# A four-stage kernel: sixteen narrow output projections, a later place for additions and scaling, and a rearranged state-space stage

## The chip, the cores and the metric

The kernel runs on one core of a Trainium2 chip. The time is device microseconds of one execution; a profiled execution, taken by the hardware profiler, has a span and a trace. Engines are named as in the profile: PE is TensorE (matrix products), PEld its weight loads, DVE is VectorE, ACT is ScalarE, POOL is GpSimd, SP is SyncE. PEclk is the granted clock of TensorE as a share of 2.4 GHz (0.50 is 1.2 GHz).

## The reference

`x` has four batches of 512 rows and 512 columns. Four layers follow each other, each on the result of the one before, with `x` added where the layer is residual:

```
# 1 state space, per batch, 512 channels e, 16 states n
u     = silu(conv(in_proj @ ctx))
delta = softplus(dt_proj @ (x_proj @ u)[:16] + bias)
state = state * exp(delta * A) + delta * u * B_t     # along 512 steps
y     = (sum_n(state * C_t) + D * u) * silu(z)
# 2 experts: router, ternary weights with one mask for each of 32 experts
# 3 cross attention, 32 heads of 16, rotary positions
q, k, v = x Wq, ctx Wkv
o   = softmax(q k^T / sqrt(16)) v
x   = x + o Wout + bout
# 4 gated feed-forward with 4-bit weights (1408 wide)
```

## The kernel before

Each layer is a stage with engine programs written by hand; the order of work on each engine is the order of the program, and engines wait for each other on semaphores. All activations stay in on-chip memory (SBUF), matrix products land in PSUM banks of 512 numbers per partition. In the profiled execution the state-space stage ends at about 500 us, the experts at 690, attention at 1322, the feed-forward at the end.

**State space (`stage_ssm`).** One pass handles two of the four channel tiles (W = 2) and one of 16 states, so a batch has 32 passes (j = 0 to 31) in two halves of 16. In a pass GpSimd multiplies `du` by B (line 372, `dBu`), ScalarE makes `dA` (line 336), VectorE runs two scans (line 473), and the product with C (`hC`) is made by VectorE for the first channel tile (line 428) and by GpSimd for the second (line 379). In a "whole" pass VectorE makes both products; that is each eighth pass (FULL = 8), each fourth one in the last batch (FULL_LAST = 4). TensorE adds the 16 products of a half into PSUM (`psY`, line 267, one pass four records). At the start of the next half VectorE multiplies the sum by the gate (`gate_y`, line 438), TensorE turns it back and VectorE adds it to X (`add_results`, line 446); TensorE then starts the new half with the `skip` product (line 246).

Beside these passes the next batch is prepared: 32 convolution matmuls (line 202, two records each) into the two PSUM banks of `psI`, spread over j = 0 to 19; `gate_u` and `gate_z` on ScalarE at j = 8, 13, 18, 22; `project_states` at 21; `project_steps` for channel tiles 0 and 1 at 23 and for 2 and 3 at 25. The softplus is split: ScalarE writes |v| to `acc` and Relu(v) to `delta` (`split_step`), then `soften` makes log(1 + exp(-|v|)) in `acc`, and `add_delta` on VectorE (line 402) adds the two: for the first half at j = 27 of the batch before, for the second half at j = 8 of its own batch. One pass later `weigh_u` (line 408) makes `du`.

**Attention.** One batch after the other. The scores of a batch are made twice: first as rows, to find each row's maximum, then as columns, with the maxima subtracted by a second matmul, for the exponentials. A batch has 8 groups of 4 heads (NG = 8), a group 4 steps, and a step 4 row scores (`score`, line 1236, into one bank) with a `tensor_reduce` on VectorE for each (line 1628). The row scores run 6 steps (LEAD = 6) ahead of the column scores (lines 1259, 1262), exponentials (line 1453) and value products (line 1272), so steps s = -6 to -1 of a batch hold row scores alone. When a group's 16 maxima are done, `keep_maxima` on VectorE writes their negative as two halves of 16 bits (lines 1524, 1525), and TensorE transposes them (line 1242). When a group's values are complete, TensorE turns the results (line 1280), and `normalise` on VectorE takes reciprocals of the row sums (line 1509) and multiplies (line 1512) into `late_heads`.

Row scores, transposed maxima, turned results and the pieces of the output projection share a ring of three PSUM banks (`att_ring`); `ring_order` writes down whose turn it is, and a claim waits for the reader of the item three places back. The projection of a batch's heads through `Wout` runs in the attention of the next batch: 4 "turn" pieces (transposes, line 1216) and 8 "out" pieces (line 1224), each 128 rows by 256 columns. `piece_at` puts 4 turns and 5 outs in the lead steps, two out pieces in s = 0 and one in s = 1. VectorE adds an out piece to X (`add_projection`, line 1500) right after the maximum of the score that precedes it. The bias `bout` is added by GpSimd (line 1661) at the start of a batch.

Of the kernel before, what the change touches and what calls it, by code (L numbers as in the profile page):

```python
# [79 lines left out]
def stage_ssm(nc, X, ident, scratch, ins):  # L80
# [9 lines left out]
    FULL, FULL_LAST = 8, 4  # L90
    LAST = TOTAL - PER
    STEP = 5
    with ExitStack() as ctx:
# [77 lines left out]
        with nc.Block() as block:  # L171
# [20 lines left out]
            def _(pe):  # L192
                def convolve(nb, m):
# [3 lines left out]
                    if i == 0:  # L197
                        if e >= 2:
                            pe.wait_ge(u_done, DT * nb + e - 1)
                        elif nb >= 1:  # L200
                            pe.wait_ge(relu_done, DT * nb)
# [11 lines left out]
                def project_steps(nb, e):  # L213
                    pe.wait_ge(xdbl_sb, nb + 1)
                    if e >= 2:
                        pe.wait_ge(relu_done, DT * nb + e - 1)
# [20 lines left out]
                for g, b, hh, n in passes():  # L237
# [9 lines left out]
                    if b + 1 < B:  # L247
                        if j == 0:
# [3 lines left out]
                        for m in range(DT * DC * CK):  # L252
                            if j == m // (DC * CK) * STEP + m % (DC * CK) * STEP // (DC * CK):
                                convolve(b + 1, m)
                        if j == 21:
                            project_states(b + 1)
                        if j == 23 or j == 25:
                            project_steps(b + 1, j - 23)
                            project_steps(b + 1, j - 22)
# [11 lines left out]
            def _(act):  # L271
# [24 lines left out]
                def split_step(nb, e):  # L296
                    act.wait_ge(dtp, DT * nb + e + 1)
                    nc.scalar.activation(acc[:, e, :], psI[:, e % 2, :], ACT.Abs, bias=par[:, e, DC + 1:DC + 2]).then_inc(abs_done, 1)
                    nc.scalar.activation(delta[:, nb % 2, e, :], psI[:, e % 2, :], ACT.Relu, bias=par[:, e, DC + 1:DC + 2]).then_inc(relu_done, 1)  # L299
# [24 lines left out]
                for g, b, hh, n in passes():  # L324
# [18 lines left out]
                    if j == 5:  # L343
# [4 lines left out]
                    if b + 1 < B:  # L348
                        if j in (8, 13, 18, 22):
                            e = (8, 13, 18, 22).index(j)  # L350
# [44 lines left out]
            def _(dve):  # L395
                chain = Tally(dve, own)

                def add_delta(nb, hh):
                    dve.wait_ge(l_done, steps(nb, hh))
                    dve.wait_ge(relu_done, DT * nb + (hh + 1) * W)  # L400
                    part = delta[:, nb % 2, hh * W:(hh + 1) * W, :]
                    nc.vector.tensor_tensor(part, part, acc[:, hh * W:(hh + 1) * W, :], ALU.add).then_inc(delta_done, 1)
# [61 lines left out]
                for g, b, hh, n in passes():  # L464
# [16 lines left out]
                    if b == 0 and j == 4:  # L481
# [3 lines left out]
                    if j == 8:  # L485
                        add_delta(b, 1)
                    if j == 9:
# [468 lines left out]
def stage_attention(nc, X, ident, ident16, gate, results, ahead, late, ins):  # L956
# [19 lines left out]
    with ExitStack() as ctx:  # L976
# [53 lines left out]
        WIDE = D // 2  # L1030
        PIECES = (("turn", 0), ("turn", 1), ("out", 0), ("out", 1), ("turn", 2), ("out", 2), ("out", 3), ("turn", 3),
                  ("out", 4), ("out", 5), ("out", 6), ("out", 7))
# [13 lines left out]
        def piece_at(s, n, ob):  # L1046

            slot = (s + LEAD) * 2 + n // 2
            if ob is None or n % 2 == 0 or slot % 4 == 3 or slot // 4 * 3 + slot % 4 >= len(PIECES):
                return None  # L1050
            return PIECES[slot // 4 * 3 + slot % 4]
# [30 lines left out]
        def batch(b, ob, run):  # L1082
# [100 lines left out]
            def on_tensor(pe):  # L1183
# [26 lines left out]
                def project_out(kind, n):  # L1210
# [7 lines left out]
                    else:  # L1218
                        t, w = divmod(n, 2)
# [18 lines left out]
                def turn_maxima(g):  # L1238
                    pe.wait_ge(nm_done, g + 1)
# [227 lines left out]
            def on_vector(dve, chain):  # L1467
# [27 lines left out]
                def add_projection(n):  # L1495
                    t, w = divmod(n, 2)
# [17 lines left out]

                def keep_maxima(m):
                    dve.wait_ge(maxed, (m + 1) * G * NT)
                    if first and m == 0:
                        dve.wait_ge(consts, 4)
                    if m >= 3:
                        dve.wait_ge(nm_turned, m - 2)  # L1520
                    elif b and m == 0:
                        dve.wait_ge(prev["nm_turned"], NG)
                    nm_hi, nm_lo = (nm[:, m % 3].rearrange("p t (j x) -> p t j x", j=G)[:, :, :, x] for x in range(2))
                    chain.link(nc.vector.tensor_scalar(nm_hi, mx[:, m % 3], -1.0, None, ALU.mult))
                    nc.vector.scalar_tensor_tensor(out=nm_lo, in0=mx[:, m % 3], scalar=-1.0, in1=nm_hi,
                                                   op0=ALU.mult, op1=ALU.subtract).then_inc(nm_done, 1)
# [93 lines left out]
                if b:  # L1620
                    dve.wait_ge(prev["nm_done"], NG)
                for s, (g, kt), (m, mk) in steps():
                    for n in range(NT):
                        if m < NG:
                            i = (m * NT + mk) * NT + n
                            j, qt = slot_of(mk, n)
                            dve.wait_ge(scored, i + 1)
# [540 lines left out]
```

## Time and profile before

| | us |
|---|---|
| runs | 1684.6, 1687.27, 1692.52 |
| median | 1687.27 |
| profiled execution, its own time | 1687.02 |
| its span | 1685.2 |
| PE busy | 1476.6 (88%) |
| VectorE busy | 1364.7 (81%) |
| ScalarE busy | 931.3 (55%) |
| GpSimd busy | 660.0 (39%) |

Busy shares are means over four stages with different limits; a stage has to be read for itself, by the busy time of the engines in a window and by the idle time in front of single instructions. A row of the timeline may stand for several instructions of one kind in a row (x4); its duration runs from the first start to the last end, and neighbouring instructions overlap a little. The bracket at the end of a row gives how long the engine had been idle before it, and which instruction's end released it.

### The profile page before, as it was taken

How to read it: one execution, taken by the hardware profiler on the slowest of the kernel's cores; microseconds unless marked ns; L12 is line 12 of the kernel's file. 1: busy time of each engine (PE TensorE's matmuls, PEld its weight loads, DVE VectorE, ACT ScalarE, POOL GpSimd, SP SyncE). 2: the span in 40 equal slices, each digit the busy share in tenths (PEclk: the TensorE clock that was granted, in tenths of full speed). 3: DMA queues.
4: the chain of work that ended last, by engine and by line, in shares of the span. 5: the costliest groups of instructions: out<-in, count | busy, mean ns of one | idle time of the engine just before them, and what ended most of it. 6: DMA issues, size and time to landing. Idle time of an engine off the chain costs nothing. (4 is left out here: it accounts for less than half of the span.)

```text
span 1685.2 us, 20370 instructions
## 1 busy us (share of the span) xinstructions
PE 1476.6 (88%) x6524; PEld 612.2 (36%) x6524; DVE 1364.7 (81%) x2010; ACT 931.3 (55%) x1237; POOL 660.0 (39%) x442
## 2 busy tenths in 40 slices
PE   5898998997664887889989998999899888999998
PEld 1332433432223432433344334333433333343433
DVE  6999989989998975899877976897689499666654
ACT  3756566575336100557665765576467544556554
POOL 2999999999981613200010010000000133344333
PEclk8899998998897899879999999999999999999999
DMA  7455555455549983410001000100100400000000
GB/s 254 115 148 150 137 154 147 137 155 154 152 98 244 239 171 112 169 48 1 1 1 47 2 1 8 28 1 1 35 1 2 104 1 1 25 1 25 1 25 26
DMA packets 65256, 131.50 MB, mean 78 GB/s; under 512 B 11377, under 2 KB 11377, under 8 KB 64385
## 3 DMA queue, kind: packets, MB, share of 16 engines
q1 hardware_dynamic: 53104, 104.07, 21.6%
q0 software_dynamic: 7168, 25.17, 6.5%
q10 hardware_dynamic: 4880, 0.95, 0.3%
q8 instruction: 56, 0.92, 0.2%
q14 instruction: 48, 0.39, 0.1%
HBM read 134.11 MB, written 12.85 MB: 87 GB/s over the span
## 5 line engine op out<-in xcount | busy, mean ns | idle before, releaser
L1628 DVE TENSOR_REDUCE att_mx<-att_ring 128x1 f32<-128x512 f32 x512 | 322.2, 683 | 40.7 <-PE att_ring L1236 35.2
L372 POOL TENSOR_TENSOR ssm_dBu<-ssm_du,ssm_BC 128x1024 f32<-128x1024 f32 x128 | 304.6, 2386 | 17.4 <-DVE ssm_du L408 17.4
L1453 ACT ACTIVATE att_Pr<-att_psT 128x1024 f32<-128x1024 f32 x256 | 249.0, 1023 | 87.1 <-PE att_psT L1262 83.9
L267 PE MATMUL ssm_psY<-ssm_hC,ident 128*128 128x512 f32 x512 | 255.3, 629 | 35.9 <-POOL ssm_hC L379 18.4
L336 ACT ACTIVATE ssm_dA<-ssm_delta,ssm_negA 128x512 f32<-128x512 f32 x256 | 165.3, 682 | 165.4 <-DVE ssm_hC L428 164.0
L1819 POOL TENSOR_TENSOR mlp_both<-mlp_first,mlp_third 128x512 f32<-128x512 f32 x88 | 126.6, 1439 | 219.6 <-ACT mlp_first L1939 102.3
L2053 DVE SCALAR_TENSOR_TENSOR mlp_first<-mlp_psQ,mlp_s_gu,mlp_first 128x512 f32<-128x512 f32 x176 | 131.6, 748 | 98.5 <-ACT mlp_first L1939 88.3
L473 DVE TENSOR_TENSOR_SCAN ssm_dA<-ssm_dA,ssm_dBu 128x512 f32<-128x512 f32 x148 | 178.3, 1217 | 17.1 <-ACT ssm_dA L336 13.7
L1236 PE MATMUL att_ring<-att_KT,att_QT 64*128 64x512 f16 x512 | 167.2, 390 | 12.6 <-DVE att_mx L1628 5.1
L267 PEld LDWEIGHTS ssm_psY<-ssm_hC,ident 128*128 128x128 f32 x512 | 96.1, 198 | 186.2 <-issue 91.1
L1872 PE MATMUL mlp_psD<-mlp_Wd,mlp_hT 128*128 128x512 f32 x352 | 160.2, 599 | 2.9 <-DVE X L2000 2.9
L1859 PE MATMUL mlp_psQ<-mlp_xh,late_Vgu 128*128 128x512 f16 x352 | 135.4, 385 | 16.0 <-DVE mlp_first L2053 13.2
L379 POOL TENSOR_TENSOR ssm_hC<-ssm_dBu,ssm_BC 128x512 f32<-128x512 f32 x108 | 142.6, 1320 | 14.7 <-DVE ssm_dBu L473 13.7
L1661 POOL TENSOR_TENSOR X<-X,late_bout 128x512 f32<-128x512 f32 x12 | 14.9, 1269 | 317.4 <-DVE att_Pr L1473 317.4
L1272 PE MATMUL att_psO<-att_Pr,att_V 128*32 128x512 f32 x1024 | 136.4, 604 | 1.4 <-ACT att_Pr L1453 1.4
L1860 PE MATMUL mlp_psQ<-mlp_xl,late_Vgu 128*128 128x512 f16 x352 | 135.0, 384 | 0.0
L473 DVE TENSOR_TENSOR_SCAN ssm_dBu<-ssm_dA,ssm_dBu 128x512 f32<-128x512 f32 x108 | 128.8, 1193 | 0.0
L1259 PE MATMUL att_psT<-att_QT,att_KT 64*128 64x512 f16 x512 | 124.6, 381 | 0.7
L1262 PE MATMUL att_psT<-att_nmT,att_pick 64*128 64x512 f16 x512 | 123.6, 378 | 0.0
L1810 POOL MEMSET mlp_eps<- 128x1 f32 x1 | 0.1, 103 | 311.0 <-POOLq L67 311.0
L1939 ACT ACTIVATE mlp_first<-mlp_psQ,mlp_s_gu 128x512 f32<-128x512 f32 x88 | 60.3, 686 | 102.4 <-PE mlp_psQ L1860 102.0
L202 PE MATMUL ssm_psI<-ssm_ctxP,ssm_w_tap 128*128 128x512 f32 x192 | 97.8, 623 | 6.5 <-ACT ssm_delta L299 6.5
(286 smaller groups left out, 2291.6 us busy)
## 6 DMA issues: line engine op xcount, KB each, us to landing
ssm_BC<-bc_rows SPq DMA_DIRECT2D x128, 512.0 KB, 4.8
moe_W<-in_masksT POOLq DMA_DIRECT2D x32, 512.0 KB, 9.1
late_words<-in_gate_upT SPq DMA_DIRECT2D x32, 176.0 KB, 3.9
X<-in_x SPq DMA_DIRECT2D x4, 1024.0 KB, 10.9
rows<-moe_XP SPq DMA_DIRECT2D x4, 1024.0 KB, 16.0
out_x<-X SPq DMA_DIRECT2D x3, 1024.0 KB, 4.3
mlp_Wd<-in_downT SPq DMA_DIRECT2D x8, 352.0 KB, 9.7
ssm_ctxP<-in_ctxT SPq DMA_DIRECT2D x4, 512.0 KB, 12.3
```

The costliest lines, as they stand in the source:

```text
L267: nc.tensor.matmul(psY[:, w, :], ident[:], hC[:, w, g % RC, :], start=False, stop=(n == DS - 1)).then_inc(summed, 1)
L336: nc.scalar.activation(dA[:, q % RA, :], delta[:, b % 2, e, :], ACT.Exp, scale=negA[:, e, n:n + 1]).then_inc(dA_done, 1)
L372: nc.gpsimd.tensor_tensor(dBu[:, g % RB], du[:, b % 2, hh * W:(hh + 1) * W, :], BC[:, g % RING, 0, :].unsqueeze(1).broadcast_to([P, W, S]) ...
L379: nc.gpsimd.tensor_tensor(hC[:, 1, g % RC, :], dBu[:, g % RB, 1, :], BC[:, g % RING, 1, :], ALU.mult).then_inc(hC_done[1], 1)
L473: nc.vector.tensor_tensor_scan(h, dA[:, q % RA, :], dBu[:, g % RB, w, :], 0.0, ALU.mult, ALU.add).then_inc(h_done, 1)
L1236: nc.tensor.matmul(out, QT[rows, pair, qt * P:(qt + 1) * P], KT[rows, pair, :], start=True, stop=True).then_inc(scored, 1)
L1272: mm = nc.tensor.matmul(psO[32 * j:32 * j + 32, :], V[:, kt, HV * (g * G + j):HV * (g * G + j) + 32], Pr[:, (i + j // 2) % NP_, j % 2, :], ...
L1453: nc.scalar.activation(Pr[:, i % NP_], psT[:, i % 2], ACT.Exp).then_inc(exp_done, 1)
L1628: nc.vector.tensor_reduce(mx[:, m % 3, qt, row_order(j)], bank(("score", i)), AX.X, ALU.max).then_inc(maxed, 1)
L1859: nc.tensor.matmul(psQ[:, g, :], Vgu[:, g, cols], xh[:, b % 2, g, :], start=True, stop=False)
L1860: nc.tensor.matmul(psQ[:, g, :], Vgu[:, g, cols], xl[:, b % 2, g, :], start=False, stop=True).then_inc(grp, 1)
L1872: mm = nc.tensor.matmul(psD[:, t, :], hT[:, J % HT, t * P:(t + 1) * P], Wd[:, j, :], start=(j == 0), stop=(j == JT - 1))
```

## The change

In the state-space stage: whole passes come each fourth time in every batch. The Relu of `split_step` is written in place in PSUM (`psI`) and `add_delta` reads it there, writing `delta`; `add_delta` of the second half stands at j = 4, `weigh_u` at 6, `soften` at 3. Because `psI` is now in use until then, the first convolution waits for the second `add_delta` of the running batch and the 32 convolution matmuls go over j = 4 to 19, two in each pass; `gate_u` and `gate_z` stand at j = 11, 15, 19, 22, and `project_steps` 2 and 3 at j = 28, after the first half's `add_delta`. In batch 0 a reciprocal moves from j = 4 to 5.

In attention: the out pieces are 128 columns wide and there are 16 of them. The 4 turns and 8 outs take the 12 places of the lead steps, two in each step; the other 8 outs go one into each of the steps s = 0 to 7. An out piece is added one maximum later than before. `normalise` stands after the first maximum of the next step (kt = 2) where row scores are still running, else at its old place. The maxima are reduced with a negative sign, and GpSimd splits them (`tensor_copy`, `tensor_tensor` subtract) after its bias additions.

```diff
-    FULL, FULL_LAST = 8, 4
+    FULL, FULL_LAST = 4, 4
-    STEP = 5
+    BEGIN, STEP = 4, 4
@@ convolve
-                            pe.wait_ge(relu_done, DT * nb)
+                            pe.wait_ge(delta_done, HALVES * nb)
@@ project_steps
-                        pe.wait_ge(relu_done, DT * nb + e - 1)
+                        pe.wait_ge(delta_done, steps(nb, 0))
@@ order on TensorE
-                            if j == m // (DC * CK) * STEP + m % (DC * CK) * STEP // (DC * CK):
+                            if j == BEGIN + m // (DC * CK) * STEP + m % (DC * CK) * STEP // (DC * CK):
-                        if j == 23 or j == 25:
-                            project_steps(b + 1, j - 23)
-                            project_steps(b + 1, j - 22)
+                        if j == 23 or j == 28:
+                            for e in range(0 if j == 23 else W, W if j == 23 else DT):
+                                project_steps(b + 1, e)
@@ split_step
-                    nc.scalar.activation(delta[:, nb % 2, e, :], psI[:, e % 2, :], ACT.Relu, bias=par[:, e, DC + 1:DC + 2]).then_inc(relu_done, 1)
+                    act.wait_ge(abs_done, DT * nb + e + 1)
+                    nc.scalar.activation(psI[:, e % 2, :], psI[:, e % 2, :], ACT.Relu, bias=par[:, e, DC + 1:DC + 2]).then_inc(relu_done, 1)
@@ order on ScalarE
-                    if j == 5:
+                    if j == 3:
                         soften(b, 1)
-                        if j in (8, 13, 18, 22):
+                        if j in (11, 15, 19, 22):
@@ add_delta
-                    part = delta[:, nb % 2, hh * W:(hh + 1) * W, :]
-                    nc.vector.tensor_tensor(part, part, acc[:, hh * W:(hh + 1) * W, :], ALU.add).then_inc(delta_done, 1)
+                    part = slice(hh * W, (hh + 1) * W)
+                    nc.vector.tensor_tensor(delta[:, nb % 2, part, :], psI[:], acc[:, part, :], ALU.add).then_inc(delta_done, 1)
@@ order on VectorE
-                    if b == 0 and j == 4:
+                    if b == 0 and j == 5:
-                    if j == 8:
+                    if j == 4:
                         add_delta(b, 1)
-                    if j == 9:
+                    if j == 6:
                         weigh_u(b, 1)
@@ attention: pieces
-        WIDE = D // 2
-        PIECES = (("turn", 0), ("turn", 1), ("out", 0), ("out", 1), ("turn", 2), ("out", 2), ("out", 3), ("turn", 3),
-                  ("out", 4), ("out", 5), ("out", 6), ("out", 7))
+        WIDE = D // NT
+        PIECES = (*(("turn", t) for t in range(NT)), *(("out", n) for n in range(NT * NT)))
+        DOUBLE = 2 * LEAD
@@ piece_at
-            if ob is None or n % 2 == 0 or slot % 4 == 3 or slot // 4 * 3 + slot % 4 >= len(PIECES):
+            if ob is None or n % 2 == 0 or slot < 0:
                 return None
-            return PIECES[slot // 4 * 3 + slot % 4]
+            if slot >= DOUBLE:
+                slot = DOUBLE + (slot - DOUBLE) // 2 if n == 1 else len(PIECES)
+            return PIECES[slot] if slot < len(PIECES) else None
@@ turn_maxima
-                    pe.wait_ge(nm_done, g + 1)
+                    pe.wait_ge(nm_done, 2 * (g + 1))
@@ order on VectorE, in the loop over steps and scores
+                            if m >= 3 and mk == 0 and n == 0:
+                                dve.wait_ge(nm_done, 2 * (m - 2))
                             dve.wait_ge(scored, i + 1)
-                            nc.vector.tensor_reduce(mx[:, m % 3, qt, row_order(j)], bank(("score", i)), AX.X, ALU.max).then_inc(maxed, 1)
-                        piece = piece_at(s, n, ob)
+                            nc.vector.tensor_reduce(mx[:, m % 3, qt, row_order(j)], bank(("score", i)), AX.X, ALU.max, negate=True).then_inc(maxed, 1)
+                        piece = piece_at(*((s, n - 1) if n else (s - 1, NT - 1)), ob)
                         if piece and piece[0] == "out":
                             add_projection(piece[1])
-                    if mk == NT - 1 and m < NG:
-                        keep_maxima(m)
-                    if kt == 1 and g >= 1:
+                        if n == 0 and kt == 2 and g >= 1 and m < NG:
+                            normalise(g - 1)
+                    if kt == 1 and g >= 1 and s + 1 + LEAD >= STEPS:
                         normalise(g - 1)
@@ order on GpSimd, after the bias additions
+                for m in range(NG):
+                    nm_hi, nm_lo = (nm[:, m % 3].rearrange("p t (j x) -> p t j x", j=G)[:, :, :, x] for x in range(2))
+                    pool.wait_ge(maxed, (m + 1) * G * NT)
...
+                    nc.gpsimd.tensor_copy(nm_hi, mx[:, m % 3]).then_inc(nm_done, 1)
+                    pool.wait_ge(nm_done, 2 * m + 1)
+                    nc.gpsimd.tensor_tensor(nm_lo, mx[:, m % 3], nm_hi, ALU.subtract).then_inc(nm_done, 1)
```

## Rows read from the trace of the kernel before

**Rows 1.** Windows, state space: PE, PEld, DVE, ACT, POOL busy; PEclk; DMA.

```profile
159.75:275.75 116.00, 104.27 (x233) 42.82 (x232) 109.72 (x113) 71.38 (x98) 111.45 (x61) 0.94 0.52 146
...
391.75:498.50 106.75, 78.43 (x157) 28.97 (x156) 104.35 (x115) 46.66 (x70) 102.40 (x55) 0.90 0.54 143
```

**Rows 2.** Timeline of VectorE, second batch: start, duration, instruction, idle before.

```profile
189.44 5.80 DVE L402 TENSOR_TENSOR ssm_delta<-ssm_delta,ssm_acc 128x1024 f32<-128x1024 f32 x1
...
222.34 1.29 DVE L438 TENSOR_TENSOR ssm_yo<-ssm_psY,ssm_zs 128x512 f32<-128x512 f32 x2 [1.41 <-PE ssm_psY L267]
...
244.64 2.35 DVE L473 TENSOR_TENSOR_SCAN ssm_dA<-ssm_dA,ssm_dBu 128x512 f32<-128x512 f32 x2 [2.86 <-ACT ssm_dA L336]
```

**Rows 3.** Timeline of TensorE in the same batch.

```profile
196.78 1.88 PE L202 MATMUL ssm_psI<-ssm_ctxP,ssm_w_tap 128*128 128x512 f32 x4
198.50 1.88 PE L267 MATMUL ssm_psY<-ssm_hC,ident 128*128 128x512 f32 x4
...
230.32 2.17 PE L202 MATMUL ssm_psI<-ssm_ctxP,ssm_w_tap 128*128 128x512 f32 x4
```

**Rows 4.** Line 402: its instructions (min/median/max), and its group (busy, mean).

```profile
L402 DVE TENSOR_TENSOR ssm_delta<-ssm_delta,ssm_acc x8: 1224/2456/7582, 38.0 to 421.5; 128x1024 f32<-128x1024 f32 x8
...
L402 DVE TENSOR_TENSOR ssm_delta<-ssm_delta,ssm_acc 128x1024 f32<-128x1024 f32 x8 | 30.1, 3762 | 2.2 <-ACT ssm_acc L306 2.2
```

**Rows 5.** Windows, attention: a lead, steps 0 to 7, a steady group.

```profile
875.00:898.62 23.62, 19.26 (x101) 11.58 (x101) 16.23 (x30) 9.03 (x10) 0.00 (x0) 1.00 0.31 72
898.62:926.68 28.06, 27.53 (x189) 11.08 (x191) 22.97 (x42) 17.23 (x19) 0.00 (x0) 1.00 0.03 11
...
921.26:933.07 11.81, 11.62 (x92) 3.78 (x88) 10.96 (x22) 8.84 (x10) 0.00 (x0) 1.00 0.01 1
```

**Rows 6.** Timeline of a steady step of attention, TensorE and VectorE.

```profile
931.58 0.39 PE L1236 MATMUL att_ring<-att_KT,att_QT 64*128 64x512 f16 x1
...
932.00 0.69 DVE L1628 TENSOR_REDUCE att_mx<-att_ring 128x1 f32<-128x512 f32 x1
...
932.49 0.39 PE L1236 MATMUL att_ring<-att_KT,att_QT 64*128 64x512 f16 x1
...
933.07 0.25 DVE L1509 RECIPROCAL att_rec<-att_ring 128x16 f32<-128x16 f32 x1
...
933.35 0.42 DVE L1512 TENSOR_TENSOR late_heads<-att_ring,att_rec 128x256 f32<-128x256 f32 x1
...
933.92 0.37 PE L1236 MATMUL att_ring<-att_KT,att_QT 64*128 64x512 f16 x1 [0.18 <-DVE late_heads L1512]
...
935.54 0.40 PE L1242 MATMUL att_ring<-ident,att_nm 128*128 128x128 f16 x4
```

**Rows 7.** Who waited for line 1512: us, times.

```profile
  PE att_ring L1236: 3.8, 20
```

**Rows 8.** Timeline of a lead, TensorE and VectorE.

```profile
879.82 1.99 PE L1224 MATMUL att_ring<-late_Wout,late_xo 128*128 128x256 f32 x8 [0.36 <-ACT late_xo L1383]
881.75 0.39 PE L1236 MATMUL att_ring<-att_KT,att_QT 64*128 64x512 f16 x2
...
883.60 1.99 PE L1224 MATMUL att_ring<-late_Wout,late_xo 128*128 128x256 f32 x8
...
881.92 0.42 DVE L1500 TENSOR_TENSOR X<-X,att_ring 128x256 f32<-128x256 f32 x1 [1.14 <-PE att_ring L1224]
882.26 2.48 DVE L1628 TENSOR_REDUCE att_mx<-att_ring 128x1 f32<-128x512 f32 x4
```

**Rows 9.** The page's groups: GpSimd's bias additions.

```profile
L1661 POOL TENSOR_TENSOR X<-X,late_bout 128x512 f32<-128x512 f32 x12 | 14.9, 1269 | 317.4 <-DVE att_Pr L1473 317.4
```

**Rows 10.** Timeline of eight narrow records elsewhere; weight loads of line 1224.

```profile
516.41 0.98 PE L900 MATMUL moe_psO<-moe_stack,moe_XST 128*128 128x32 f32 x8
...
L1224 PEld LDWEIGHTS att_ring<-late_Wout,late_xo x192: 186/190/191, 879.8 to 1228.1; 128*128 128x128 f32 x192
```

**Rows 11.** Window in the first batch's lead of attention.

```profile
730.00:742.00 12.00, 11.20 (x31) 3.15 (x31) 11.76 (x21) 2.58 (x3) 0.00 (x0) 0.50 0.42 102
```

More of the change, by code:

```diff
@@ L247, in _ @@
                     if b + 1 < B:
-                        if j == 0:
+                        if j == BEGIN:
                             pe.wait_ge(ctx_in[b + 1], 16)
@@ L348, in _ @@
                     if b + 1 < B:
-                        if j in (8, 13, 18, 22):
-                            e = (8, 13, 18, 22).index(j)
+                        if j in (11, 15, 19, 22):
+                            e = (11, 15, 19, 22).index(j)
                             gate_u(b + 1, e)
@@ L1218, in project_out @@
                     else:
-                        t, w = divmod(n, 2)
+                        t, w = divmod(n, NT)
                         if b == 1 and n == 0:
@@ L1495, in add_projection @@
                 def add_projection(n):
-                    t, w = divmod(n, 2)
+                    t, w = divmod(n, NT)
                     cols = slice(w * WIDE, (w + 1) * WIDE)
@@ L1513, in normalise @@
                                             rec[:].unsqueeze(3).broadcast_to([P, NT, G, HD]), ALU.mult).then_inc(o_done, 1)
[L1515 to L1526, printed above, removed]
                 def row_stats(g):
@@ L1620, in on_vector @@
                 if b:
-                    dve.wait_ge(prev["nm_done"], NG)
+                    dve.wait_ge(prev["nm_done"], 2 * NG)
                 for s, (g, kt), (m, mk) in steps():
@@ L1661, in on_gpsimd @@
                     nc.gpsimd.tensor_tensor(X4[:, ob, t, :], X4[:, ob, t, :], bout[:], ALU.add).then_inc(biased, 1)
+                if first:
+                    pool.wait_ge(consts, 8)
+                else:
+                    pool.wait_ge(biased, NT)
+                    pool.wait_ge(prev["nm_done"], 2 * NG)
+                for m in range(NG):
+                    nm_hi, nm_lo = (nm[:, m % 3].rearrange("p t (j x) -> p t j x", j=G)[:, :, :, x] for x in range(2))
+                    pool.wait_ge(maxed, (m + 1) * G * NT)
+                    if m >= 3:
+                        pool.wait_ge(nm_turned, m - 2)
+                    elif b and m == 0:
+                        pool.wait_ge(prev["nm_turned"], NG)
+                    if m >= 1:
+                        pool.wait_ge(nm_done, 2 * m)
+                    nc.gpsimd.tensor_copy(nm_hi, mx[:, m % 3]).then_inc(nm_done, 1)
+                    pool.wait_ge(nm_done, 2 * m + 1)
+                    nc.gpsimd.tensor_tensor(nm_lo, mx[:, m % 3], nm_hi, ALU.subtract).then_inc(nm_done, 1)
             return project, (on_sync, on_tensor, on_scalar, on_vector, on_gpsimd)
```

## The prediction, as put on record before the result

> **What bounds the kernel now.** I started with the chain of work that ended last. It lies in the last stage, which the change doesn't touch, so it says nothing about the two stages that are edited. What binds those must be read stage by stage: first the windows (busy time of each engine in each batch), then the timeline of single engines inside a window, with the idle time in front of an instruction and who ended it.
>
> In the windows of the first stage the reader should compare two batches. A batch with a successor takes 116.00 us, and VectorE (109.72) and GpSimd (111.45) are both nearly full, while TensorE is busy for 104.27 at a granted clock of 0.94 [rows 1]. The last batch, which already runs with a whole pass every fourth time and has no convolution beside it, takes 106.75 us with VectorE at 104.35. So about 107 is what VectorE and GpSimd alone would need, and the rest of the 116 comes from elsewhere. The timeline shows where [rows 2]: VectorE waits 1.41 us for TensorE's sums before the gate of a half (222.34), and 2.86 us for ScalarE before the scan at 244.64; ScalarE there waits for the convolution. TensorE's own timeline is without a gap between: four records take 1.72 us from start to start, be they convolution or sums [rows 3]. So in the first half of a batch TensorE is the late one, although it isn't the busiest on average. The other visible loss is the addition at line 402: 1.22 us alone, 7.58 us at worst, 30.1 for the eight of them [rows 4], 5.80 in the batch read here [rows 2].
>
> In attention the steady group of four steps is plain: 11.81 us, of which TensorE is busy 11.62 at full clock [rows 5]. Only one wait is left in it, TensorE on `late_heads`, 0.18 us each time, 20 times, 3.8 us in all [rows 6, 7]. VectorE has 10.96 of 11.81. So what delays the `late_heads` product there delays the end; what VectorE is merely relieved of gains at most those 0.18. In the lead steps of batches 1 to 3 no engine is full (TensorE 19.26 of 23.62, VectorE 16.23 [rows 5]): this is a chain that goes round through a ring of three banks, from a piece to its addition to the next claim.
>
> **First stage, part by part.** *Whole passes every fourth time instead of every eighth, batches 0 to 2:* 12 products more on VectorE, 12 fewer on GpSimd. Both come to the pace of the last batch, about 107 [rows 1]. *Addition out of PSUM, four passes earlier:* its duration should fall to about 1.2, the price alone [rows 4]. The eight take 30.1, less 8 x 1.22, or 20 us of VectorE. That is the upper bound of this edit; the lower bound is nothing, if VectorE waits for TensorE afterwards anyway. The Trainium skill, "SBUF — State Buffer", section "Who interferes with whom", says that a VectorE instruction with two inputs in SBUF contends with a GpSimd instruction that reads SBUF, that the first one holds the shared ports for its whole duration, and that one with at most one input in SBUF doesn't contend. By that rule the whole 20 us would come off VectorE, and the stage would be shorter by up to that; the trace agrees as to the 7.58 us row, but it doesn't show that VectorE is the path.
>
> *What is late next.* The Relu now stays in PSUM in the banks that the convolution needs, so the first convolution of the next batch waits for the second addition, after pass 4 instead of at pass 0. Before, pass 8's addition began 29.69 us after its batch (189.44 against 159.75 [rows 2]); nine passes with the gate and the results (1.2 each) took that, so a pass 3.0, five and those two 17.2 and the addition 1.2: convolution from 18.4. From there TensorE does two convolution matmuls and a pass of sums per pass, 1.72 + 1.72 = 3.43 us [rows 3], through pass 15: 18.4 + 12 x 3.43 = 59.5, where it was 222.34 - 159.75 = 62.6. VectorE, now at a pace near 3.2, is there at about 56, and waits nearly 4 us instead of 1.41. Second half: the gate to the next convolution took 222.34 to 230.32, 8.0 us [rows 2, 3], so 67.6; four more passes at 3.43 less the last sums, 79.9; ScalarE and scan 23 at 83.6, where it was 244.64 - 159.75 = 84.9. From scan 23 to the end of the batch the work was 31.1 (275.75 - 244.64) and is the same within 0.3 (two products more, one addition shorter). A batch takes about 115 instead of 116. The earlier weighting of u (pass 6 instead of 9) and softplus (pass 3 instead of 5) lie in front of the 4 us wait and cost nothing while that wait is there; without it they could cost VectorE some 4 us a batch if the weighting, which still reads two SBUF operands, takes over the long stall. Steps 2 and 3 of the projection, from pass 25 to 28, run beside sums of only 1.72 per pass: nothing. Batch 3 saves on one addition, of about the median length (2.46 - 1.22), some 1.2. Stage: 3 x (-1) - 1.2 = **-4**, bounds -20 (VectorE and GpSimd set the pace) and +6 (TensorE's clock is low when the convolution begins, as at 230.32, where four records took 2.17 instead of 1.88 [rows 3]).
>
> **Attention, part by part.** *Normalising after the first maximum of the next step.* Before: reciprocal at 933.07, product 933.35 to 933.77, TensorE at 933.92 [rows 6]; ahead of the reciprocal lie the two operations that keep the maxima, 932.69 to 933.07. After: VectorE first reduces the score that starts at 932.49. A score reaches its maximum 0.42 after its start (931.58 to 932.00), a maximum takes 0.60 from start to start (2.48 for four [rows 8]): reciprocal at 932.49 + 0.42 + 0.60 = 933.51, product 933.79 to 934.21, TensorE 934.36. That is +0.44 each. Nothing hides it, since the third score claims the bank of the results. 20 of them: 5 per batch, **+8.8**, and the move of the maxima to GpSimd, by itself worth at most 20 x 0.18 = 3.6, is contained in it. The latency of GpSimd's two operations has cover: 2.8 us from a group's last maximum (932.69) to TensorE's transposes (935.54 [rows 6]). They queue behind the bias additions (1.27 us, 4 per batch [rows 9]), which wait for an event before the scores, so I cost them at nothing; 5 us per batch if not.
>
> *Narrow pieces.* A wide piece keeps TensorE 1.93 us (879.82 to 881.75 [rows 8]), eight records. By length a record of 256 takes 0.24 and one of 512 0.43, so one of 128 about 0.15: 1.18 a piece. Bounds: 0.98, the row of eight records of 32 [rows 10], and 8 x 0.19 = 1.52, if weight loads [rows 10] don't overlap. I take 1.1, between the row of 32 and the slope. 16 x 1.1 = 17.6 instead of 8 x 1.93 = 15.4.
>
> *Lead steps.* A piece claims the bank of the piece two ahead in the ring's turn, which its addition must free. The addition now follows the maximum of the score behind it: score to maximum 0.42, maximum 0.60, addition some 0.30 (0.42 for twice the width), to TensorE 0.12, piece 1.1, less 0.06 of overlap: 2.47 us per piece. With wide pieces the loop took 881.81 to 883.60 from a piece's end to the next one's start, 1.79, with two maxima and the addition between [rows 8]. Now all four turns go first, so the first piece starts at about 882.6 instead of 879.8; seven more at 2.47 end at 899.9; with the last piece and half a cycle the first steady score is at 901.5, before at 898.62: **+2.9** a batch (+1.9 with 0.98 per piece, +6 with 1.52).
>
> *Steady steps 0 to 7.* They took 28.06 with three wide pieces [rows 5], 28.06 - 3 x 1.93 = 22.3 without. After: 22.3 + 8 x 1.1 + one normalising of 0.44, and a guess of 0.2 per step for the claim of a bank behind a later addition, half of the 0.42 from a score to its maximum: 33.1, **+5** a batch (bounds +3 and +8.5).
>
> Sum: batch 0 5 x 0.44 = +2; batches 1 to 3 each 2.9 + 5 + 4 x 0.44 = 9.7, together +29; first stage -4: **+27**, on the profiled execution's 1687.02 (span 1685.2), which is 0.25 under the median, so **1714**.
>
> **The rivals.**
> *Not slower: TensorE isn't the path of the first stage.* Place: the gate before pass 16 and scan 23. Price: batches 0 to 2 fall to the last batch's pace, 106.75 - 1.2, plus the next batch's first addition (1.2) and weighting (some 2), 108.8 instead of 115, three times -6.2: 1695, and with the low ends of attention (1 and 2 less in each of three batches) 1686. It decides when a pass of sums and two convolution matmuls takes TensorE under 3.2 us. For it: the long rows of line 402 go, and with them what VectorE loses there. Against it: TensorE's records have no gap there and it is busy 104 of 116.
> *TensorE's clock falls in the lead steps.* In batch 0's lead, where TensorE did only scores at VectorE's pace, the granted clock was 0.50, the level of 1.2 GHz [rows 11]. After the change TensorE works about 18 of 26.5 us in the leads of batches 1 to 3. If it falls, a piece takes about 2.2 and a cycle 3.6: seven cycles, 8 a batch, +24: 1738. Against it: 19.26 of 23.62 held 1.00.
> *Weight loads bound the narrow pieces* (1.52): 3.1 in the leads and 8 x 0.42 in the steps, 6.5 a batch, +19: 1733. Against it: eight records of 32 with loads of the same size fit into 0.98.
> *The later addition and normalising don't land on the path,* because VectorE's queue drains ahead: of attention only the 2.2 us of longer pieces a batch and the turns' place, some +11 instead of +31, remain: 1694.
>
> **How the numbers follow.** Forecast 0.48 (own range 1704 to 1723), first rival 0.17, clock 0.13, weight loads 0.10, no cost of the deferrals 0.12. About 0.5%, 8.4 us, is what a measurement of this kernel can tell from no change: faster means under 1679, slower above 1695.7. The first and the last rival lie at that upper bound; together they give 1694 - 19 = 1675, which is where "faster" has its 0.08; 0.14 of the two stays within 0.5%, 0.07 lies above. Slower: 0.48 + 0.13 + 0.10 + 0.07 = 0.78. The range leaves out the two low rivals together and the far end of the clock's: 1690 to 1735.
>
> **What would show it.** In the steady group of four steps the window should be 12.25 instead of 11.81, with TensorE's wait on `late_heads` near 0.62. The eight narrow pieces of a lead should follow at about 2.5 us, and steps 0 to 7 take about 33. In the first stage the rows of line 402 should all be near 1.2, batches 0 to 2 near 115, with 4 us of idle time on TensorE's sums before the gate. I am wrong if a batch there is under 112, if the granted clock of the leads is under 0.9, or if the steady group is no longer than before.

## The result and the profile after

| | before | after |
|---|---|---|
| median, us | 1687.72 | 1740.73 |
| range of the runs | 1684.6 to 1692.52 | 1732.58 to 1742.18 |
| profiled execution, its span | 1687.02, 1685.2 | 1740.87, 1739.1 |

The ratio is 1.0302 (95%: 1.0261 to 1.0342): slower by 53 us, where the forecast was +27 and the range ended at 1735. The sign was right, the size was half. The last stage is untouched, so the comparison goes stage by stage, from one mark to the same mark (the first row score of each batch).

| stretch | before | after | difference | forecast |
|---|---|---|---|---|
| state space, to VectorE's last addition to X | 499.98 | 499.01 | -1.0 | -4 |
| from there to attention's first score | 223.4 | 224.7 | +1.3 | 0 |
| attention, batch 0 | 151.6 | 154.7 | +3.1 | +2 |
| batch 1 | 160.8 | 178.0 | +17.2 | +9.7 |
| batch 2 | 160.9 | 172.2 | +11.3 | +9.7 |
| batch 3 and what follows | 488.5 | 510.5 | +22.0 | +9.7 |

Three batches that do the same work became longer by 17, 11 and 22 us. The windows over the first 26.44 us of the three leads (columns as in [rows 5]; that is the whole lead in batch 2, while the leads of batches 1 and 3 went on to 31.1 and 36.4 us), and over the steps 0 to 7 of batch 2, show what tells them apart:

```profile
878.37:904.81 26.44, 18.79 (x111) 12.65 (x111) 15.44 (x28) 9.13 (x10) 0.52 (x2) 0.83 0.30 75
1056.33:1082.77 26.44, 17.81 (x125) 12.00 (x125) 16.93 (x31) 7.85 (x9) 0.52 (x2) 1.00 0.24 56
1228.52:1254.96 26.44, 20.00 (x94) 13.30 (x94) 13.59 (x25) 7.25 (x8) 0.53 (x2) 0.60 0.24 56
1082.77:1117.35 34.58, 31.56 (x230) 14.68 (x229) 22.51 (x42) 18.17 (x19) 1.04 (x4) 1.00 0.01 1
```

The granted clock, the third column from the right, is 0.83, 1.00 and 0.60, where the same leads before had 1.00 [rows 5]. Only batch 2 ran at full clock, and it is the batch whose +11.3 is near the forecast. In batch 1 the clock was at its low level, 0.50 (1.2 GHz), from 17.4 to 34.5 us after the lead's begin, in batch 3 from 5.2 to 39.3:

```profile
895.77:912.87 17.10, 13.97 (x56) 9.93 (x56) 6.64 (x13) 2.90 (x3) 0.00 (x0) 0.50 0.11 31
1233.72:1267.82 34.10, 27.03 (x105) 18.23 (x104) 15.20 (x29) 5.25 (x5) 0.53 (x2) 0.50 0.19 43
```

In batch 3 that is ahead of the first out piece (8.2 us); TensorE's longest idle time in the lead until then was 1.16 us, a wait for ScalarE. TensorE's timeline in the leads, first batch 2 and then batch 3:

```profile
1063.88 1.16 PE L1227 MATMUL att_ring<-late_Wout,late_xo 128*128 128x128 f32 x8
1064.97 0.39 PE L1239 MATMUL att_ring<-att_KT,att_QT 64*128 64x512 f16 x2
1066.34 1.16 PE L1227 MATMUL att_ring<-late_Wout,late_xo 128*128 128x128 f32 x8 [0.97 <-DVE X L1503]
...
1236.74 2.08 PE L1227 MATMUL att_ring<-late_Wout,late_xo 128*128 128x128 f32 x8
1238.75 0.61 PE L1239 MATMUL att_ring<-att_KT,att_QT 64*128 64x512 f16 x2
1240.33 2.08 PE L1227 MATMUL att_ring<-late_Wout,late_xo 128*128 128x128 f32 x8 [0.97 <-DVE X L1503]
```

At full clock the loop is 1066.34 - 1063.88 = 2.46 us long, with 1.09 for the piece; at the low level it is 3.59. In both TensorE is idle for 0.97 us until VectorE's addition (line 1503). In the steady groups the results come 12.32 us apart (1305.57 to 1317.89 in batch 3), before 11.81 [rows 5]. Timeline of TensorE and VectorE there, which answers to [rows 6]:

```profile
1317.89 0.66 PE L1283 MATMUL att_ring<-ident,att_OT 128*128 128x128 f32 x4
1318.48 0.39 PE L1239 MATMUL att_ring<-att_KT,att_QT 64*128 64x512 f16 x1
1318.49 0.60 PE L1262 MATMUL att_psT<-att_QT,att_KT 64*128 64x512 f16 x2
...
1318.98 0.69 DVE L1620 TENSOR_REDUCE att_mx<-att_ring 128x1 f32<-128x512 f32 x1 [0.28 <-PE att_ring L1239]
...
1319.58 0.25 DVE L1512 RECIPROCAL att_rec<-att_ring 128x16 f32<-128x16 f32 x1
1319.87 0.42 DVE L1515 TENSOR_TENSOR late_heads<-att_ring,att_rec 128x256 f32<-128x256 f32 x1
1320.44 0.37 PE L1239 MATMUL att_ring<-att_KT,att_QT 64*128 64x512 f16 x1 [0.70 <-DVE late_heads L1515]
```

VectorE sits idle for 0.28 us in front of the maximum that was put before the reciprocal, and TensorE then waits 0.70 instead of 0.18. In the state-space stage, line 403 (formerly 402) and the waits of VectorE in batch 1, which answer to [rows 4] and [rows 2]:

```profile
L403 DVE TENSOR_TENSOR ssm_delta<-ssm_psI,ssm_acc x8: 1206/1218/1226, 37.7 to 409.5; 128x1024 f32<-128x1024 f32 x8
```

```profile
220.81 1.29 DVE L439 TENSOR_TENSOR ssm_yo<-ssm_psY,ssm_zs 128x512 f32<-128x512 f32 x2 [4.54 <-PE ssm_psY L267]
...
244.83 2.35 DVE L474 TENSOR_TENSOR_SCAN ssm_dA<-ssm_dA,ssm_dBu 128x512 f32<-128x512 f32 x2 [3.98 <-ACT ssm_dA L337]
```

All eight additions take 1.2 us now, so 20 us of VectorE are gone there. The 12 products more took back about 7 of them, and the rest went into two waits: in this batch 4.54 us for TensorE's sums (1.41 before) and 3.98 for ScalarE (2.86 before), in the whole stage 12.3 us (6.1 before) and 22.9 (13.7 before). The stage is 1 us shorter in this pair of executions. In the profiles of the runs below its end, with the changed code, lies between 497.3 and 501.4 us, with the old code between 500.0 and 501.7, so one pair doesn't fix a size this small.

### The profile page after: what moved, and what is told of

Read it like the earlier page. It is cut to its first block and busy times, and to the rows that moved or that the text cites. A ratio compares the mean times of both kernels' runs of the same rounds, so it can differ in the third digit from the quotient of the medians.

```text
span 1739.1 us, 20857 instructions
## 1 busy us (share of the span) xinstructions
PE 1494.3 (86%) x6716; PEld 635.9 (37%) x6716; DVE 1354.0 (78%) x1982; ACT 935.6 (54%) x1237; POOL 666.3 (38%) x494
## 5 line engine op out<-in xcount | busy, mean ns | idle before, releaser
L1620 DVE TENSOR_REDUCE att_mx<-att_ring 128x1 f32<-128x512 f32 x512 | 329.7, 685 | 122.0 <-PE att_ring L1239 118.1
L267 PE MATMUL ssm_psY<-ssm_hC,ident 128*128 128x512 f32 x512 | 247.9, 618 | 37.9 <-POOL ssm_hC L380 19.8
L1668 POOL CAST att_nm<-att_mx 128x16 f16<-128x16 f32 x32 | 8.1, 253 | 635.3 <-DVE att_mx L1620 635.3
L474 DVE TENSOR_TENSOR_SCAN ssm_dA<-ssm_dA,ssm_dBu 128x512 f32<-128x512 f32 x160 | 191.7, 1215 | 25.5 <-ACT ssm_dA L337 22.9
L1239 PE MATMUL att_ring<-att_KT,att_QT 64*128 64x512 f16 x512 | 172.4, 402 | 20.4 <-DVE late_heads L1515 11.9
L380 POOL TENSOR_TENSOR ssm_hC<-ssm_dBu,ssm_BC 128x512 f32<-128x512 f32 x96 | 124.4, 1296 | 31.8 <-DVE ssm_dBu L474 31.1
L474 DVE TENSOR_TENSOR_SCAN ssm_dBu<-ssm_dA,ssm_dBu 128x512 f32<-128x512 f32 x96 | 114.5, 1193 | 0.0
L429 DVE TENSOR_TENSOR ssm_hC<-ssm_dA,ssm_BC 128x512 f32<-128x512 f32 x160 | 103.8, 664 | 0.0
L1239 PEld LDWEIGHTS att_ring<-att_KT,att_QT 64*128 64x128 f16 x512 | 41.9, 94 | 167.1 <-issue 151.0
## 6 DMA issues: line engine op xcount, KB each, us to landing
ssm_ctxP<-in_ctxT SPq DMA_DIRECT2D x4, 512.0 KB, 12.3
```

The costliest lines, as they stand in the source:

```text
L267: nc.tensor.matmul(psY[:, w, :], ident[:], hC[:, w, g % RC, :], start=False, stop=(n == DS - 1)).then_inc(summed, 1)
L474: nc.vector.tensor_tensor_scan(h, dA[:, q % RA, :], dBu[:, g % RB, w, :], 0.0, ALU.mult, ALU.add).then_inc(h_done, 1)
L1239: nc.tensor.matmul(out, QT[rows, pair, qt * P:(qt + 1) * P], KT[rows, pair, :], start=True, stop=True).then_inc(scored, 1)
L1620: nc.vector.tensor_reduce(mx[:, m % 3, qt, row_order(j)], bank(("score", i)), AX.X, ALU.max, negate=True).then_inc(maxed, 1)
```

## The experiments

**The state-space part alone** (the kernel before with every edit of `stage_ssm`):

> The kernel before with the state-space part of the change alone. If the two stages are independent and the trace of after is read rightly (state space ends 0.97 us earlier), 1687 - 1 = 1686, no difference that can be measured, with first halves of a batch near 57 us instead of 60 and second halves near 58 instead of 56. Rival: the state-space part costs something that shows only later (the later start of a transfer or of the experts, where after lost 1.3 us): 1688 to 1690.

1686.34 us, ratio 0.9992 (0.9981 to 1.0004): no difference that can be measured, as expected. So the loss is attention's.

**Normalise back** (the changed kernel):

```diff
-                        if n == 0 and kt == 2 and g >= 1 and m < NG:
-                            normalise(g - 1)
-                    if kt == 1 and g >= 1 and s + 1 + LEAD >= STEPS:
+                    if kt == 1 and g >= 1:
                         normalise(g - 1)
```

> The changed kernel with normalise at its old place, at the end of the step kt = 1. Theory: the wait of TensorE on late_heads, 0.70 us each in 20 places after, is all on the path, and goes to nothing since the maxima are now kept by GpSimd: -20 x 0.70 = -14, 1727. By the step on record (0.44 each, and 0.18 that stays): -9, 1732. Rival: the deferral is off the path, the wait only moves to the next claim: 1741.

1727.87 us, ratio to before 1.0215 (1.0174 to 1.0255), 12.9 less than after. The waits of scores on `late_heads` are gone. The gain is near the theory's 14, but it isn't a clean size: in this profile all three leads had stretches at the low clock (granted clock of their first 26 us 0.59, 0.83 and 0.98), which this edit doesn't touch.

**The addition back** (the changed kernel):

```diff
-                        piece = piece_at(*((s, n - 1) if n else (s - 1, NT - 1)), ob)
+                        piece = piece_at(s, n, ob)
```

> The changed kernel with each out piece added right after the maximum of the score before it, as before. Theory (the later addition makes the loop of the lead 2.45 us instead of some 1.8, and the sparse work lets TensorE's clock fall): seven loops of 0.65 less in three leads, -14, and the granted clock of all three leads stays at 1.00, up to -16 more; 1711 to 1727. Rival (narrow pieces as such make the lead long): the loop stays near 2.4, 1736 to 1741, and the clock still falls in one or two leads.

1703.9 us, ratio to before 1.0085 (1.0055 to 1.0116): 36.8 us less than after, the largest single part, and more than the theory's range. The pieces follow each other every 1.62 us instead of 2.46, and the sixteenth starts 50.9 us after its lead's begin in batch 1, at full clock (58.0 in after's undisturbed batch 2): three times 7 is 21. The clock gives some 11.5 more: low stretches cost 16.6 us after (see below), and here 2.5 in each of two leads, which began at the low level (mean 0.86 over their first 24 us) and were back at 1.00 after 7 us. Of what remains, 3.4 us lie in the last stage of this execution, from the last results to the end (363.8 us instead of 367.2), which no edit touches.

**Useless work in the waits** (the changed kernel, ahead of the claim in `project_out`):

```diff
+                    if kind == "out" and 1 <= n < 2 * NT:
+                        pe.wait_ge(xT_done, NT)
+                        for _ in range(3):
+                            nc.tensor.matmul(psT[:, 0, 0, :], KT[:, 0, 0:P], KT[:, 0, :], start=True, stop=True)
```

> The changed kernel with three useless matmuls (64 columns more of nothing that is read: 128 x 512 in 16 bits, some 0.22 us each) before the claim of out pieces 1 to 7 of each lead, in the time in which TensorE waits for the addition: 63 in all, 14 us of work more. Theory (the granted clock of the leads fell because TensorE worked too little there): clock 1.00 in all three leads, the loop at 2.45 to 2.5 in all of them, time -10 to -16: 1725 to 1731 although work is added. Rival (the clock falls for another reason, or the leads' length isn't due to it): 1741 to 1755.

(The text on record speaks of 64 columns; each of the added matmuls is one of 128 x 512.) 1728.9 us, ratio to before 1.0242 (1.0218 to 1.0267): 11.8 us less than after, with 63 matmuls more. TensorE's timeline in the lead of batch 1, where line 1217 is the added work:

```profile
886.79 1.16 PE L1231 MATMUL att_ring<-late_Wout,late_xo 128*128 128x128 f32 x8 [0.22 <-DVE X L1507]
887.88 0.39 PE L1243 MATMUL att_ring<-att_KT,att_QT 64*128 64x512 f16 x2
888.20 0.82 PE L1217 MATMUL att_psT<-att_KT 128*128 128x512 f16 x3
889.24 1.16 PE L1231 MATMUL att_ring<-late_Wout,late_xo 128*128 128x128 f32 x8 [0.22 <-DVE X L1507]
```

The loop is 2.45 us, the wait for the addition has shrunk from 0.97 to 0.22, and the granted clock of the first 26 us of the three leads is 1.00, 0.87 and 1.00. Filling the wait can't shorten anything but by the clock, and the three leads are 82.9 us long together instead of 94.0. In batch 2 the clock still fell 5.1 us after the lead's begin, but it was back at 12.0 us, behind the first added matmuls (10.8 us), where after had stayed low until 39.3 in batch 3. So the thin work of the loops kept the clock low, and that cost some 12 us in the median. The fall at a lead's begin is another matter: it came before any added work here, and in two of the runs below with wide pieces (GpSimd's maxima alone, and `e7`) in all three leads, for 3.4 and 7 us. No run shows what sets it off.

**Both deferrals back** (the two diffs above together):

> The changed kernel with both deferrals undone: out pieces added after the maximum before them, normalise at the end of the step kt = 1. The narrow pieces, GpSimd's maxima and the state-space part stay. Theory (the deferrals' costs add up): undoing the addition's gave -37 and undoing normalise's -13, together 1741 - 50 = 1691, which leaves some +8 for the narrow pieces less the 4 that GpSimd's maxima are worth. Rival (the two lie behind each other, so that with one gone the other costs nothing): 1700 to 1704.

1687.33 us, ratio 0.9997 (0.9988 to 1.0007): all 53 us are gone. With normalise's 16.6 after the addition's 36.8 the two costs add up; what remains of the change, taken together, is worth nothing. Less the 6.4 that GpSimd's maxima gain by themselves (next run) and the 0.8 of the state-space part, the narrow pieces cost some 7 us: about the 3 x 2.2 of their longer time on TensorE. The traces agree: at full clock a lead takes 20.44 us instead of the 23.61 before, but the steps 0 to 7 take 32.55 instead of the 27.43 of the next run, together +1.95 a batch.

**GpSimd's maxima alone** (the kernel before with that part; on VectorE `keep_maxima` goes, on GpSimd the loop of the change's diff comes):

> The kernel before with one part of the change alone: the maxima reduced with a negative sign and split on GpSimd. Theory (TensorE's only wait in the steady group is the 0.18 us on late_heads, and the 0.38 us of the two VectorE operations stand ahead of it): 20 waits go, -3.6: 1683.5. Rival (something else is late by then, or GpSimd's operations come late for the transposes): 1687 or slower.

1681.3 us, ratio 0.9959 (0.9945 to 0.9972), 6.4 us less, where 3.6 was expected. Nobody waits for `late_heads` any more, and the gain is larger than that wait: in the steady groups the reciprocals come 11.47 us apart (935.99 to 947.46) instead of 11.81, so a group gains 0.34, nearly the 0.38 of the two VectorE operations that went to GpSimd. From the end of its lead a batch is 2.0 us shorter (135.17 instead of 137.16 for batch 1), batch 0 as a whole 1.2. The profiled execution itself took 1686.35 us, since the clock was at 0.50 for 3.4 us in each of its three leads, from 4.8 us after their begin, which made them 1.65 us longer.

**The later addition alone** (the kernel before with the one line of the addition's diff the other way round):

> The kernel before with the later addition alone (wide pieces at their old places, everything else as before). Theory (the later addition lengthens the loop through the ring, whatever the width): the next claim of a bank comes 0.6 to 0.7 later behind five pieces of a lead and little behind the three in the steps, 3 batches: +6 to +12, 1693 to 1699, with the clock at 1.00 since wide pieces keep TensorE busier. Rival (only narrow pieces suffer): 1687.

1706.12 us, ratio 1.0095 (1.0071 to 1.012): +18, more than the theory's range. Timeline of TensorE in a lead, wide pieces (line 1224):

```profile
883.90 0.39 PE L1236 MATMUL att_ring<-att_KT,att_QT 64*128 64x512 f16 x2
885.49 0.50 PE L1236 MATMUL att_ring<-att_KT,att_QT 64*128 64x512 f16 x2 [1.20 <-DVE X L1500]
886.00 1.99 PE L1224 MATMUL att_ring<-late_Wout,late_xo 128*128 128x256 f32 x8
```

A score now waits 1.20 us for the addition, where it was 0.35 before. The eighth piece starts 34.4 us after the lead's begin instead of 30.1: three times 4.4 is 13. In batches 2 and 3 the granted clock was at 0.50 for 3.4 us each, which cost 1.5 and 1.7 us, so the expectation that wide pieces hold 1.00 missed. The order of the addition costs with either width.

**Half of the convolution left out** (the state-space part alone, `range(0, DT * DC * CK, 2)` for the convolution's matmuls):

> The kernel of the state-space part alone, with half of the convolution matmuls of batches 1 to 3 left out (the four odd ones of each eight; the state-space outputs of these batches are therefore other numbers). Theory (TensorE's convolution and sums are the path of the first stage, so that VectorE's gain at line 402 goes into waiting): one matmul a pass instead of two, 2.57 us of TensorE per pass, under VectorE's 3.2; the waits of 4.5 us before the gate and 4 to 5 us before scan 23 go, a batch falls from 115 to some 109, three times -6: 1668. Rival (TensorE is not the path, the waits only show where VectorE has time): 1683 to 1687.

1667.45 us, ratio 0.9871 (0.9829 to 0.9913), where 1668 was expected. The wait before the gate fell from 4.54 to 0.74 us, the one before scan 23 to 1.47, and a batch takes 109.0 us (164.39 to 273.40 between the skip products). So TensorE's convolution and sums are the path in the batches that have a convolution beside them.

**Whole passes every fourth time alone** (`FULL, FULL_LAST = 4, 4` in the kernel before):

> The kernel before with whole passes every fourth time in all batches, and nothing else. Theory (GpSimd's pace isn't the path where TensorE is late): the first half ends with TensorE's sums as before, the second half saves 1 us at most; 1684 to 1687. Rival (GpSimd's 111 of 116 us set the pace): GpSimd has 12 products less, 12 x 1.23 = -15: 1672.

1682.37 us, ratio 0.9968 (0.9951 to 0.9986): -4.3, between theory and rival. VectorE waits 4.76 us for TensorE's sums, as the theory said, but line 402 changed, though its own code did not:

```profile
L402 DVE TENSOR_TENSOR ssm_delta<-ssm_delta,ssm_acc x8: 1226/2241/2310, 38.0 to 417.7; 128x1024 f32<-128x1024 f32 x8
```

Its longest row is 2.31 us, before 7.58 [rows 4]. With this alone most of the stall is gone, though not for certain: in `e11` (below), whose state-space code is the same, one of the eight rows is 5.69 us. The other state-space edits give the gain back, as the part as a whole is worth 1 us. The profiles show the wait that grows: VectorE waits 8.2 us for ScalarE's `dA` in this run's stage and 22.9 in the changed kernel's. That the later convolution is behind it would fit; no run takes it by itself.

**Another layout:** 8 wide pieces, all in the lead, additions and normalise at their old places, with the change's state-space part (`e7`) or with `FULL` alone (`e11`); both have GpSimd's maxima.

```diff
-        WIDE = D // NT
-        PIECES = (*(("turn", t) for t in range(NT)), *(("out", n) for n in range(NT * NT)))
+        WIDE = D // 2
+        PIECES = (*(("turn", t) for t in range(NT)), *(("out", n) for n in range(2 * NT)))
```

> Neither kernel's layout: 8 wide pieces (256 columns), 4 turns and all 8 outs in the 12 places of the lead, none in the steady steps; additions and normalise at their old places; GpSimd's maxima and the state-space part of the change. By the loop (the score-only part of 0.53 us that the narrow pieces left between them with additions at once, plus 1.93 for a wide piece: 2.46), first out at 7.55, the lead ends at 7.55 + 8 x 2.46 + 0.6 = 27.8, and the steps 0 to 7 take 22.7: 50.5 instead of 51.7, -1.2 per batch; with -3.6 for the maxima and -1 for the state space: 1679. Rival (a wide piece in the steady steps hides more of itself, 1.79 us instead of 2.46, so moving three of them out loses): 1685 to 1688.

> What the single runs favour, put together: the state-space stage of before with whole passes every fourth time (alone 4.3 us less), GpSimd's maxima (alone 6.4 less), and the layout with 8 wide pieces that all stand in the lead (some 3 less beyond that); additions and normalise at their old places. If the parts add up: 1687 - 14 = 1673. Rival (the state-space gain is lost again, as in the changed kernel): 1677.

1677.15 us, ratio 0.9935 (0.9921 to 0.9948), and 1673.51 us, ratio 0.9913 (0.9893 to 0.9933): the second is 14 us under the kernel before, as the parts add up, and 67 under the changed one. The state-space gain isn't lost in it. Its wide pieces follow each other every 2.58 us (10.13 to 12.71 after the lead's begin) at a clock of 1.00, where the profile of `e7` has some 7 us at the low clock in each lead.

## Why the prediction missed

**The step that failed** is that the forecast took the granted clock of the leads as 1.00 and put its cost at nothing. It left that cost to the rival "TensorE's clock falls in the lead steps", at 0.13, on the ground that 19.26 busy of 23.62 us had held 1.00. After, TensorE is busy 17.8 of 26.44 in the undisturbed lead, as the rival said ("about 18 of 26.5"), and in two of three leads the clock fell. Against batch 2 this cost 5.9 us in batch 1 and 10.7 in batch 3: 16.6 of the 27 us that are missing. The rival had the cycle right (3.59; 3.6 on record). Its 8 us a lead and +24 for all three were not what came: one lead kept its clock, one lost it midway, and the one that was low from 5.2 us on lost more than 8, as the low clock held through nearly all of the lead and 3 us of the steady steps, not in seven cycles alone. That the clock can differ from one lead to the next, with the same work, was in neither case. The run at 1732.58 had a mean granted clock of 0.941, the three others 0.933 to 0.937, which goes with fewer low stretches.

**Mis-sized terms.** *Steady steps 0 to 7:* +5 on record, 34.58 - 28.06 = +6.5 measured. The runs divide the eight steps: 21.9 us without any piece (`e7`), 32.6 with narrow pieces and no deferral (both back), 33.5 with the later normalise as well (the addition back), 34.6 after. So the term that was too small is the piece, (32.55 - 21.89) / 8 = 1.33 us instead of 1.1, and normalising, 0.98 instead of 0.44; the later addition costs 0.14 a step, and the guess of 0.2 covers it. TensorE's row scores and column scores run beside each other (1318.48 and 1318.49 above), and a piece of 1.09 stands between such rows; that it costs them this overlap is an explanation, which no run separates from other waits. Three batches: 4.5. *Normalising:* +0.44 on record, 0.70 - 0.18 = +0.52 measured, 1.6 us in 20 places. The step was read rightly, from the score through the maximum and the reciprocal; it fell short since the maximum started 0.50 after its score instead of 0.42. The limit that the prediction set to the move of the maxima, 0.18 a place, was wrong: the results come 11.47 us apart with that move alone, 11.81 before and 12.32 after. *First stage:* -4 on record, -1 measured. From skip product to skip product batch 1 is 0.7 us shorter (168.42 to 283.71, before 167.32 to 283.34) and batch 3 up to its end 1.6, as the sum has it, but batch 0 is 1.1 longer and batch 2 0.2, which were taken as -1 each. (The sum's 79.9 is 79.6 by its own terms, which changes nothing.) *Between the stages:* 1.3 us, which belong to no term: over the profiles of the other runs the same stretch varies from 223.3 to 226.2 us with the same code. Batch 0's 0.9 above its term belongs to normalising in part. Together 16.6 + 4.5 + 1.6 + 3 + 1.3 make the 27.

**Right:** the lead's loop (2.47 on record, 2.46 measured), the price of a narrow piece (1.1; 1.09), the length of an undisturbed lead (+2.9; 26.44 - 23.62 = +2.82; luck in part, as the eighth piece starts 25.4 us after the lead's begin instead of the 24.9 of the sum, and the first steady score 1.1 after it instead of 1.6), the wait before the gate ("nearly 4"; 4.54), the fall of all rows at line 402, and that TensorE swallows what VectorE gains there; leaving out half of the convolution gave the time that this reading gives.

**Line 402 and the shared ports.** By the rule of the Trainium skill, "SBUF — State Buffer", section "Who interferes with whom", a VectorE instruction with at most one input in SBUF, outside its two-port modes, doesn't contend with GpSimd. The trace agrees: with one operand in PSUM the addition takes 1.22 us in all eight rows, 20 us less on VectorE. The time did not fall with it. The prediction's "the trace agrees as to the 7.58 us row" holds for the contention, not for its length. A lock that the first instruction holds for its whole duration, as the prediction has it from there, fits the rows of 2.2 to 2.5 us, which end 1.1 us behind one GpSimd instruction; the long rows outlast more than one. GpSimd beside the 5.80 us row that starts at 189.44 [rows 2], and then GpSimd and VectorE with `FULL` alone:

```profile
188.28 2.35 POOL L372 TENSOR_TENSOR ssm_dBu<-ssm_du,ssm_BC 128x1024 f32<-128x1024 f32 x1
190.59 1.26 POOL L379 TENSOR_TENSOR ssm_hC<-ssm_dBu,ssm_BC 128x512 f32<-128x512 f32 x1
191.82 2.33 POOL L372 TENSOR_TENSOR ssm_dBu<-ssm_du,ssm_BC 128x1024 f32<-128x1024 f32 x1
...
187.56 1.28 POOL L379 TENSOR_TENSOR ssm_hC<-ssm_dBu,ssm_BC 128x512 f32<-128x512 f32 x1
187.62 2.31 DVE L402 TENSOR_TENSOR ssm_delta<-ssm_delta,ssm_acc 128x1024 f32<-128x1024 f32 x1
188.79 3.34 POOL L372 TENSOR_TENSOR ssm_dBu<-ssm_du,ssm_BC 128x1024 f32<-128x1024 f32 x1
```

Before, the addition ended at 195.24, 1.1 us behind the third GpSimd instruction. With `FULL` alone it ended 1.1 us behind one, and GpSimd's next instruction took 3.34 instead of 2.35. GpSimd also runs less far ahead there: it waits for VectorE's scans 24 times instead of 11. That this is what shortens the row would fit; no run measured it by itself.

**The other rivals.** "Weight loads bound the narrow pieces" fell: 1.09 us, not 1.52. "The deferrals don't land on the path" fell: undoing them gave all of it back. "TensorE isn't the path of the first stage" fell with the half convolution.

## What to carry to other kernels

Where a ring of few buffers closes a loop between two engines, put the operation that frees a buffer first in the other engine's queue; here one maximum put ahead of it made the loop 2.46 us instead of 1.62, although VectorE was busy only 16.93 of 26.44 us. When a change makes TensorE wait more, look for the granted clock as a second cost, and price it as a case of its own with real weight: here it was a third of the loss. And take a bundle of edits apart: two of these parts were gains (GpSimd's maxima and the whole passes), and the bundle hid them behind a loss of 53 us.

## What the runs showed of the hardware

The granted clock of identical leads was 0.83, 1.00 and 0.60 in one execution, so a single undisturbed stretch is no proof that the clock holds. 63 matmuls whose result nobody reads, put into waits, made the kernel 11.8 us faster. The clock also fell near the begin of leads with wide pieces, and came back within 3.4 to 7 us; between the thin loops it stayed at 0.50 for 34 us. And an addition on VectorE with both operands in SBUF went from 7.58 us at worst to 2.31 when only the sharing out of the products between VectorE and GpSimd changed, with one row of 5.69 in another execution.
